# Projecting q with four column tiles of the TensorE array, and carrying its parts through DRAM

**Profile.** The page is one execution under the profiler, slowest core; times in us unless marked ns, Lnnn a source line. Parts: engine busy times, 40 slices in busy tenths (PEclk is TensorE's granted clock), DMA queues, the critical chain, the costliest instruction groups (busy, mean ns, idle before and its releaser), DMA issues.

```text
span 371.5 us, 9298 instructions; the slowest of 8 cores (367.8 to 371.5 us)
## 1 busy us (share of the span) xinstructions
PE 352.2 (95%) x3639; PEld 289.7 (78%) x3639; DVE 306.9 (83%) x677; ACT 326.1 (88%) x578; POOL 297.8 (80%) x255
## 2 busy tenths in 40 slices
PE   7672999999999999999999999999999999999995
PEld 2231898888888888888888888888888788888894
DVE  2986779889898989989898989989898989887611
ACT  1486889999999999999999999999999999979723
POOL 2354868899898988899898988899898989968701
PEclk9966899999999999999999999999999999999999
DMA  3857432627364461627364371637162340403031
GB/s 84 289 96 175 67 129 25 146 73 122 123 103 139 55 185 12 155 80 123 122 104 140 46 195 11 129 106 122 65 101 86 49 81 2 72 3 58 1 59 58
DMA packets 12573, 35.24 MB, mean 95 GB/s; under 512 B 2032, under 2 KB 4464, under 8 KB 12528
## 3 DMA queue, kind: packets, MB, share of 16 engines
q0 software_dynamic: 4320, 15.73, 27.6%
q1 hardware_dynamic: 8064, 18.81, 15.0%
q10 hardware_dynamic: 144, 0.09, 0.2%
HBM read 8.54 MB, written 24.12 MB: 88 GB/s over the span
## 4 chain that ended last, share of the span: by engine, by line
PE 92%; DVE 4%; DMA 3%; issue 0%; ACT 0%; SPq 0%; DVEq 0%
PE zpsums L372 27%; PE energy L341 15%; PE zpsums L368 9%; PE zpsums L370 9%; PE zpsums L369 9%; PE bank_a L430 4%; PE bank_b L412 2%; PE bank_b L413 2%; PE bank_b L414 2%; PE bank_a L424 2%; PE bank_a L422 2%; PE bank_a L423 2%; DMA first_sb<-in_first 1%; DMA q_sta<-q_mov 1%; PE bank_b L392 1%; PE bank_b L393 1%
## 5 line engine op out<-in xcount | busy, mean ns | idle before, releaser
L563 DVE TENSOR_SCALAR_CACHE_REDUCE energy<-energy,nbeta 128x1024 f32<-128x1024 f32 x126 | 162.2, 1288 | 26.8 <-PE energy L341 25.8
L974 POOL TENSOR_TENSOR prob_pair<-wide,prob_pair 128x1024 bf16<-128x1024 f32 x75 | 162.6, 2176 | 6.9 <-ACT prob_pair L795 4.1
L370 PE MATMUL zpsums<-ut_hi,prob_pair 128*128 128x129 f16 x595 | 112.9, 220 | 0.0
L369 PE MATMUL zpsums<-ut_lo,prob_pair 128*128 128x129 bf16 x595 | 112.9, 219 | 0.0
L368 PE MATMUL zpsums<-ut_hi,prob_pair 128*128 128x129 f16 x595 | 112.9, 221 | 0.0
L372 PE MATMUL zpsums<-ut,prob 128*128 128x129 f32 x762 | 112.8, 284 | 0.0
L372 PEld LDWEIGHTS zpsums<-ut,prob 128*128 128x128 f32 x762 | 95.7, 192 | 0.0
L783 ACT ACTIVATE wide<-energy,nbias_up 128x1024 f32<-128x1024 f32 x75 | 84.5, 1127 | 3.7 <-DVE nbias_up L568 3.2
L341 PE MATMUL energy<-q_mov,q_sta 128*128 128x512 f16 x252 | 75.8, 385 | 7.9 <-DMA q_sta<-q_mov 6.6
L369 PEld LDWEIGHTS zpsums<-ut_lo,prob_pair 128*128 128x128 f16 x595 | 58.5, 98 | 11.3
L368 PEld LDWEIGHTS zpsums<-ut_hi,prob_pair 128*128 128x128 f16 x595 | 57.9, 97 | 10.2
(11 more groups left out here) (153 smaller groups left out, 571.8 us busy)
## 6 DMA issues: line engine op xcount, KB each, us to landing
x_sb<-in_x SPq DMA_DIRECT2D x15, 512.0 KB, 4.1
out_y<-x_sb SPq DMA_DIRECT2D x15, 512.0 KB, 3.1
out_y<-hid POOLq DMA_DIRECT2D x15, 512.0 KB, 6.1
out_y<-act_t POOLq DMA_DIRECT2D x15, 512.0 KB, 5.5
q_sta<-q_mov SPq DMA_DIRECT2D x60, 32.0 KB, 2.2
x_sb<-in_x SPq DMA_DIRECT2D x2, 256.0 KB, 4.8
out_y<-last_y SPq DMA_DIRECT2D x1, 256.0 KB, 2.6
out_y<-last_y SPq DMA_DIRECT2D x2, 128.0 KB, 1.9
```

The costliest lines, as they stand in the source:

```text
L369: pe.matmul(z, hi, ut_lo[:, b % 2, n, :], start=False, stop=False)
L370: mm = pe.matmul(z, lo, ut_hi[:, b % 2, n, :], start=False, stop=(n == last))
L563: lowest = dve.tensor_scalar(e_block(b, k)[:, :], e_block(b, k)[:, :], nbeta[:, :], None, ALU.mult, ALU.min, accum_out=nbias[:, k:k + 1])
L974: pool.tensor_tensor(prob_lo(b, n), wide[:, n, :], prob_hi(b, n), ALU.subtract).then_inc(pool_lo_done, 1)
```

**Timings so far.**

- time, median of 3 runs: 372.76 us (372.19 to 373.51)
- profiled execution: its time, the span of its slowest core: 373.24 us, 371.5 us
- spans of the 8 cores: 367.8 to 371.5 us
- PE (TensorE) busy: 352.2 us, 95% of the span
- ACT (ScalarE) busy: 326.1 us, 88%
- DVE (VectorE) busy: 306.9 us, 83%
- POOL (GpSimd) busy: 297.8 us, 80%
- chain that ended last: PE 92%, DVE 4%, DMA 3%

**Reference program.**

```python
h = jnp.maximum(_layernorm(x, axis=-1), 0.0)          # x: (128, 128, 1024)
# for each batch element, C = 128 channels, N = 1024 positions, wq: (32, 128)
x_q = jnp.einsum('dc,bcn->bnd', wq, h)
x_k = jnp.einsum('dc,bcn->bdn', wq, h)
energy = jnp.einsum('bnd,bdm->bnm', x_q, x_k)
attn = jax.nn.softmax(energy, axis=-1)
attn = attn / (EPS + attn.sum(axis=1, keepdims=True))
x_v = jnp.einsum('dc,bcn->bdn', wv, h) + bv[None, :, None]
x_r = jnp.einsum('bdn,bnm->bdm', x_v, attn)
t = jnp.einsum('dc,bcn->bdn', wt, h - x_r) + bt[None, :, None]
t = (t - bn_mean) * rsqrt(bn_var + BN_EPS) * gamma + beta
return x + h + jax.nn.relu(t)
```

**Patch.** For all elements but the first, q is projected by four column tiles: the matmul for tile j writes PSUM partitions 32j to 32j+31 from 32 columns of `wq` and 256 columns of the hidden state. Its parts (high on ScalarE, low on VectorE) lie in `q_parts`; one DMA stores them to DRAM, and eight DMAs bring them from there to the row groups of `q_mov` and `q_sta`. In `attend` the float32 blocks come first for all groups but the first of an element. In the prologue and in the iteration the instructions that belong to this are placed anew. The first element is projected as before.

```diff
@@ -79,6 +79,10 @@
         hid_hi = sb("hid_hi", [P, SLOTS, N], F16)
         hid_lo = sb("hid_lo", [P, SLOTS, N], F16)
 
+        q_parts = sb("q_parts", [P, 2, 2, QUARTER], F16)
+        q_kept = nc.dram_tensor("q_kept", [2, 4, D, 2, QUARTER], F16, kind="Internal").ap()
         q_sta = sb("q_sta", [P, 2, N], F16)
         q_mov = sb("q_mov", [P, 2, N], F16)
 
@@ -163,7 +167,8 @@
         last_out = sem("last_out")
         hid_out = [sem(f"hid_out{i}") for i in range(2)]
         y_out = [sem(f"y_out{i}") for i in range(SLOTS)]
-        q_moved = [sem(f"q_moved{g}") for g in range(2)]
+        q_stored = sem("q_stored")
+        q_moved = sem("q_moved")
 
         idle_ready = sem("idle_ready")
         setup_pe = sem("setup_pe")
@@ -230,8 +235,12 @@
 
 
 
-        def attend_order(b):
-            return [*range(HB), *range(SPLIT, T), *range(HB, SPLIT)] if b else list(range(T))
+        def attend_order(b, m):
+            if b == 0:
+                return list(range(T))
+            if m == 0:
+                return [*range(HB), *range(SPLIT, T), *range(HB, SPLIT)]
+            return [*range(SPLIT, T), *range(SPLIT)]
 
         def soft_eps(b):
             return SOFT_EPS * 2.0 ** SHIFT if b else SOFT_EPS
@@ -264,6 +273,10 @@
         def e_block(b, k):
 
             return (energy + [zpsums])[k % 3] if b == 0 else energy[k % 2]
+        def q_bank(b):
+            return bank_a if b == 1 else bank_b
 
         def z_block(b, m):
 
@@ -287,26 +300,34 @@
                 sp.dma_start(x_sb[:, b, :], x[b]).then_inc(x_in[b], 16)
 
             def move_q(b):
-                for g in range(2):
-                    sp.wait_ge(split_done, 2 * b + g + 1)
-                    for group, rest in ((1, 2), (3, 3)):
-                        sp.dma_start(q_sta[group * D:(group + 1) * D, b % 2, halves(g)],
-                                     q_mov[rest * D:(rest + 1) * D, b % 2, halves(g)]).then_inc(q_moved[g], 16)
+                kept = q_kept[b % 2]
+                sp.wait_ge(split_done, b + 2)
+                if b >= 3:
+                    sp.wait_ge(q_moved, 8 * 16 * (b - 2))
+                sp.dma_start(kept.rearrange("j d a n -> (j d) a n"), q_parts[:, b % 2, :, :]).then_inc(q_stored, 16)
+                if b >= 3:
+                    sp.wait_ge(energy_done, T * (b - 1))
+                sp.wait_ge(q_stored, 16 * b)
+                for tile, parts in ((q_mov, (0, 0, 1, 1)), (q_sta, (0, 1, 0, 1))):
+                    for group, part in enumerate(parts):
+                        sp.dma_start(tile[group * D:(group + 1) * D, b % 2, :].rearrange("d (j n) -> d j n", j=4),
+                                     kept[:, :, part, :].rearrange("j d n -> d j n")).then_inc(q_moved, 16)
 
             def copy_x(b):
                 sp.wait_ge(x_in[b % SLOTS], 16 * (b // SLOTS + 1))
                 sp.dma_start(out[b], x_sb[:, b % SLOTS, :]).then_inc(x_out[b % SLOTS], 16)
 
-            copy_x(0)
-            copy_x(1)
             for c in range(B + 1):
+                if has(c + 1):
+                    move_q(c + 1)
+                if c == 0:
+                    copy_x(0)
+                    copy_x(1)
                 if has(c) and has(c + SLOTS):
 
                     sp.wait_ge(hid_done, 2 * c + 2)
                     sp.wait_ge(x_out[c % SLOTS], 16 * (c // SLOTS + 1))
                     sp.dma_start(x_sb[:, c % SLOTS, :], x[c + SLOTS]).then_inc(x_in[c % SLOTS], 16)
-                if has(c + 1):
-                    move_q(c + 1)
                 if has(c + 2) and c + 2 < LAST:
                     copy_x(c + 2)
 
@@ -326,10 +347,8 @@
         def _(pe):
             def energies(b, k):
 
-                if b and k % HB == 0:
-                    pe.wait_ge(q_moved[k // HB], 32 * b)
                 if b and k == 0:
-                    pe.wait_ge(split_done, 2 * b + 2)
+                    pe.wait_ge(q_moved, 8 * 16 * b)
                 elif k == 0:
                     pe.wait_ge(mov_done, 1)
                 elif b == 0 and k == HB:
@@ -350,7 +369,7 @@
                 elif m == 0:
 
                     pe.wait_ge(prob_done, T - 2)
-                z, order = z_block(b, m), attend_order(b)
+                z, order = z_block(b, m), attend_order(b, m)
                 first, last = order[0], order[-1]
                 for n in order:
                     if m == 0 and n == 0:
@@ -373,26 +392,31 @@
                                        start=(n == first), stop=(n == last))
                 mm.then_inc(z_done, 1)
 
-            def project_q(b, g):
-
+            def first_q(g):
+                bank = bank_a if g else bank_b
+                pe.wait_ge(high_done, g + 1)
+                pe.matmul(bank[:, :], wq_hi[:, :], hid_hi[:, 0, halves(g)], start=True, stop=False)
+                pe.matmul(bank[:, :], wq_lo[:, :], hid_hi[:, 0, halves(g)], start=False, stop=False)
+                pe.wait_ge(hid_lo_done, g + 1)
+                pe.matmul(bank[:, :], wq_hi[:, :], hid_lo[:, 0, halves(g)], start=False, stop=True).then_inc(q_done, 1)
+            def project_q(b):
+                s, bank = b % SLOTS, q_bank(b)
                 if b == 1:
-                    if g:
-                        pe.wait_ge(limit_step, 1)
-                    else:
-                        pe.wait_ge(u_raw_done, 2)
-                elif b and g == 0:
+                    pe.wait_ge(limit_step, 1)
+                else:
                     pe.wait_ge(u_raw_done, 2 * (b - 1))
-                elif b >= 3:
-                    pe.wait_ge(relu_done, 2 * (b - 3) + 2)
-                bank, s = bank_a if g else bank_b, b % SLOTS
-                if b == 0:
-                    pe.wait_ge(high_done, g + 1)
-                else:
-                    pe.wait_ge(hid_done, 2 * b + 2)
-                pe.matmul(bank[:, :], wq_hi[:, :], hid_hi[:, s, halves(g)], start=True, stop=False)
-                pe.matmul(bank[:, :], wq_lo[:, :], hid_hi[:, s, halves(g)], start=False, stop=False)
-                pe.wait_ge(hid_lo_done, 2 * b + g + 1)
-                pe.matmul(bank[:, :], wq_hi[:, :], hid_lo[:, s, halves(g)], start=False, stop=True).then_inc(q_done, 1)
+                pe.wait_ge(hid_done, 2 * b + 2)
+                for weights, first in ((wq_hi, True), (wq_lo, False)):
+                    for j in range(4):
+                        pe.matmul(bank[j * D:(j + 1) * D, 0:QUARTER], weights[:, 0:D],
+                                  hid_hi[:, s, j * QUARTER:(j + 1) * QUARTER], start=first, stop=False)
+                pe.wait_ge(hid_lo_done, 2 * b + 2)
+                for j in range(4):
+                    mm = pe.matmul(bank[j * D:(j + 1) * D, 0:QUARTER], wq_hi[:, 0:D],
+                                   hid_lo[:, s, j * QUARTER:(j + 1) * QUARTER], start=False, stop=True)
+                mm.then_inc(q_done, 1)
 
             def project_u(b, g):
 
@@ -402,7 +426,7 @@
                 elif g:
                     pe.wait_ge(u_raw_done, 2 * b + 1)
                 elif has(b + 1):
-                    pe.wait_ge(split_done, 2 * (b + 1) + 1)
+                    pe.wait_ge(split_done, b + 3)
                 else:
                     pe.wait_ge(u_raw_done, 2 * b)
                 s = b % SLOTS
@@ -435,10 +459,10 @@
 
                 if g:
                     pe.wait_ge(relu_done, 2 * b + 1)
-                elif has(b + 2):
-                    pe.wait_ge(split_done, 2 * (b + 2) + 2)
                 elif b:
                     pe.wait_ge(relu_done, 2 * b)
+                else:
+                    pe.wait_ge(split_done, 3)
                 wt_hidden(b, halves(g), bank_a[:, :])
                 add_zt(b, range(g * HB, (g + 1) * HB), bank_a[:, :])
 
@@ -462,8 +486,8 @@
 
 
             pe.wait_ge(setup_dve, WQ_DONE)
-            project_q(0, 0)
-            project_q(0, 1)
+            first_q(0)
+            first_q(1)
             pe.wait_ge(setup_dve, WT_DONE)
             pe.matmul(zpsum[0][:, 0:P], wv_sb, wt_f32[:, :], start=True, stop=True).then_inc(setup_pe, 1)
             pe.matmul(zpsum[1][:, 0:P], bv_p.to_broadcast([P, P]), wt_f32[:, :], start=True,
@@ -480,10 +504,9 @@
             energies(0, 2)
             project_u(0, 0)
             energies(0, 3)
+            project_q(1)
+            energies(0, 4)
             project_u(0, 1)
-            energies(0, 4)
-            project_q(1, 0)
-            project_q(1, 1)
             for k in range(5, T):
                 energies(0, k)
 
@@ -493,19 +516,17 @@
                     attend(c - 2, T - 1)
                 energies(c, 1)
                 attend(c - 1, 0)
+                attend(c - 1, 1)
+                energies(c, 2)
                 if has(c + 1):
-                    project_q(c + 1, 0)
-                energies(c, 2)
+                    project_q(c + 1)
                 if has(c - 2):
                     transform(c - 2, 1)
-                attend(c - 1, 1)
                 energies(c, 3)
-                if has(c + 1):
```

(104 more changed lines are left out.)

**After the run.** The kernel needs nearly the same time, 0.35% more.

| | before | after |
|---|---|---|
| time, median of 20 runs each | 373.08 us (371.27 to 373.71) | 374.14 us (372.60 to 375.84) |
| ratio to before | | 1.0035 (95%: 1.002 to 1.005) |
| profiled execution, span of its slowest core | 373.24, 371.5 us | 374.17, 372.4 us |
| PE, ACT, DVE busy | 352.2, 326.1, 306.9 us | 338.1, 315.0, 288.3 us |

The change made the kernel slower by 0.35%, although every engine that it relieves works less: TensorE by 14 us, ScalarE by 11, VectorE by 19.

The account below looks back on a forecast made before the run. The prediction took TensorE, busy without a gap, to bound the iteration, with ScalarE at 97% right behind. 372.8 us less 12 (0.85 per element over 14 elements) less 2 in the prologue gave 358.8; predicted 359 us, range 352 to 367.

Parts of the forecast that it names:

- the other moves of DVE and DMA work: Moves of VectorE and transfer work beyond the terms counted: claimed to be off the path, so no time was booked.
- The saving of the column tiles: TensorE's q projection per element: twelve 256-column matmuls in three groups take 0.5 us instead of 1.3, saving 0.8 us.
- The saving by float32 blocks first: Attend: five of an element's eight groups hide the first weight load, 0.06 us each, saving TensorE 0.3 us per element.
- The gain per iteration: Repeated iteration of one element: 0.85 us saved, as ScalarE saves less than TensorE; over 14 elements 12 us.
- TensorE's 1.1: TensorE's work saved per element in us: 0.8 from q's column tiles plus 0.3 from float32 blocks first.
- the 2 us in the prologue: Prologue, where TensorE waits 6.61 us for moved q: q's split comes some 5 us earlier, 2 us counted as saved.
- The strongest way to a slower kernel: Nine q transfers through DRAM land late among big copies; TensorE idles about 2 us per element: 385 us; slower given 0.05.

**Why the prediction was wrong.**

The forecast was 359 us (352 to 367), faster by 14 us; measured were 374.14 us beside 373.08, slower by 0.35%.

1. **The main cause is a stall of 13.4 us in the prologue that the prediction didn't look for.** The change makes two moves there. It puts the copies of elements 0 and 1 to the output behind nine transfers of q in the sync engine's order, so that the copy of element 0 goes out at 29.0 us instead of 7.3. And it puts GpSimd's accumulate onto that copy behind the normalization of element 2, which ends at 29.6 us. The accumulate is issued at 33.9 us instead of 18.4 and takes 10.1 us instead of 6.1. ScalarE can't write the hidden state of element 2 before that, since its buffer is still being read. With both moves taken back and all the rest of the change kept, the kernel takes 362.56 us (ratio to the kernel before 0.9699, 0.9683 to 0.9715). The whole change has the ratio 1.0035, so the two moves cost 0.0336 of 373 us, 12.5 us. The place of the accumulate is the larger part: with the copies alone put back the ratio is 0.9925, by the ratios 4 us won, and 10.3 us of the stall stay; putting back the accumulate too wins the other 8.4 us. With only these two moves added to the kernel before, it takes 386.9 us, 13 us more, with a stall of 14.7 us at the same place.

2. **The step that failed** is the sentence that the other moves of DVE and DMA work are off the path. It put their cost at nothing, and two of them cost 12.5 us. The diff showed them: the copies behind the moving of q, and the accumulate behind the second normalization. The chain to follow was copy, accumulate, release of the buffer, next hidden state; all its waits are in the source.

3. **The saving of the column tiles was right.** The forecast took 0.5 us for q instead of 1.3; the trace shows 0.54: three groups of four tiles 0.11 us apart, and 0.1 us on entering and on leaving the tiled form. The Trainium skill, "TensorE: Matmul & The Clock Gate", Part 3, says that column tiles run concurrently, and gives a speedup of 2.38 for three tiles of 512 columns. The trace agrees with the concurrency, and 1.30 to 0.54 is a factor of 2.4 here, for four tiles of 256 columns in place of full matmuls of 512.

4. **The saving by float32 blocks first was right as work and mostly void as time.** The forecast was 0.3 us per element, and the groups of TensorE's timeline give 0.25: an attend group behind an energy pair takes 1.53 us instead of 1.58. But in each element TensorE has to wait for the low part of a block of values, which VectorE makes. That came just in time in the kernel before; with the column tiles and the old order of blocks it is 0.25 us late, with the new order 0.44, so 0.19 of the 0.25 us go into the wait. With the old order of blocks, in the kernel with the prologue's transfers put back, the time was only 1.3 us longer in all, under 0.1 us per element. The low part takes VectorE 1.15 us where it runs beside GpSimd's subtraction for the hidden state, and 0.28 us where GpSimd does nothing; that the overlap is the cause was not tested by a run.

5. **The gain per iteration was too high for that reason.** The forecast took 0.85 us per element, having set aside 0.25 us of TensorE's 1.1 for ScalarE, 97% busy. Measured is 0.59 us in an undisturbed iteration: 20.93 us before and 20.34 after. 0.76 (q) + 0.25 (blocks) - 0.44 (the wait) makes 0.57. With the prologue's transfers put back the whole gain is 11 us where 14 were forecast; of the 2 us in the prologue 1.6 came (hidden state of element 2 at 32.04 us instead of 33.62).

6. **The strongest way to a slower kernel, as it was forecast, had the wrong transfer.** It was said that q through DRAM could come late in each iteration. After the prologue its waits sum to 1.7 us on TensorE over 270 us, though the loads' median landing time is about 4 us. In most iterations TensorE doesn't wait for q at all. It was not q that cost the gain, but what stood behind q in the same queue and behind the normalization in GpSimd's order.

TensorE's clock is a follower here: between 45 and 50 us the granted clock is 0.50, the 1.2 GHz level, where the kernel before has 1.00; TensorE had stood still for 7.6 us up to 47.66 us. That stretches an energy pair at 49.84 us to 1.03 us, where 0.43 is usual, and the sixteen float32 matmuls behind it to 2.53 us, where 1.78 is usual, so the hole costs TensorE some time beyond its own length.

**What to carry to other kernels.**

When an instruction is moved behind others in an engine's fixed order, follow everything that waits for it to the end of its chain, transfers too, and to the reuse of the buffer that they read: here ScalarE, which reads nothing of the copy, was held back for 13.4 us by a late copy and a late accumulate, through a buffer that the accumulate was still reading. A transfer issued among other large ones must be priced by its length in that crowd, not by its median. And when one engine is relieved while three others are 90% busy, look for the operand that already comes just in time, before the work saved is booked as time.

**What the runs showed of the hardware.**

- A group of four column tiles of 256 columns cost 0.11 to 0.12 us, half of one matmul of 512 columns (0.22 us), and a change between the tiled and the full form costs about 0.1 us each way.
- An accumulating transfer of 512 KB, usually 5.6 to 6.1 us, took 10.1 to 12.1 us when a second one and 512 KB loads and copies were in flight with it, and 8.3 us without the second one. The Trainium skill, "DMA: Bandwidth & Descriptors", in the section on queues, rings and completion order, says that each DMA engine takes turns between the queues that have work for it. That would fit for the transfers of the sync engine's queue beside GpSimd's; the second accumulate is in the same queue as the first. The copies of x went from a median of 3.1 us to 6.3 us in the kernel after, where q's packets were added. A run that varies the packet size alone wasn't made.
- The low part of one block of values, 128 x 129 elements, took VectorE 1.15 us, and four blocks, 128 x 516 elements, took 0.67 us, in the kernel before as well. The short one runs beside GpSimd's subtraction for the hidden state, which takes 1.16 us and starts 0.16 us earlier, and ends 0.14 to 0.15 us behind it; where it started 0.35 us or 0.46 us behind GpSimd, it took 0.95 or 0.84 us and ended there too. With GpSimd idle it took 0.28 us. That the overlap causes it was read from these times and not tested by a run.
